# Graph attention and a routed expert layer in one program: a new order of each step on all four engines, and the low halves of the expert weights made on VectorE

## The chip, the cores and the metric

The program runs on one core of a Trainium2 chip. The time is the device time of one launch in microseconds (us), and the median of the runs is what is compared. The engines of the core that matter here are TensorE (PE in the profile, with PEld for its weight loads), VectorE (DVE), ScalarE (ACT), GpSimd (POOL) and SyncE (SP, which here only issues DMAs). Each engine takes its own instructions strictly in the order in which they are written; between engines there are only semaphores.

## The reference

Sixteen graphs of 512 nodes with 256 channels go through one attention layer over a shared 512x512 mask, and then through a layer of 8 experts of which each node uses 2.

```python
def _L0_gnn_ref(x, W, a, beta, mask):
    h = jnp.einsum('bnc,cf->bnf', x, W)
    s1 = jnp.einsum('bnf,f->bn', h, a1)
    s2 = jnp.einsum('bnf,f->bn', h, a2)
    e = jax.nn.leaky_relu(s1[:, :, None] + s2[:, None, :], negative_slope=ALPHA)
    e = e * mask[None, :, :]
    att = jax.nn.softmax(e, axis=2)
    h_prime = jnp.einsum('bij,bjf->bif', att, h)
    return jax.nn.elu(h_prime + beta * h)

def _L0_ffn_ref(x, Wg, bg, W1, b1, W2, b2):
    logits = jnp.einsum('bsd,de->bse', x, Wg) + bg
    topk_vals, topk_idx = jax.lax.top_k(logits, K)
    ...
    act = jax.nn.silu(a) * g
    expert_out = jnp.einsum('bsef,efd->bsed', act, W2) + b2
    return jnp.einsum('bse,bsed->bsd', weights_per_expert, expert_out)

x = x + _L0_gnn_ref(_layernorm(x, axis=-1), L0_gnn_W, L0_gnn_a, L0_gnn_beta, adj)
x = x + _L0_ffn_ref(_layernorm(x, axis=-1), L0_ffn_Wg, ...)
```

## The kernel before

The program has two stages. The **graph stage** takes the 16 graphs (index `b`) through attention, the router and the write of every node's row to a table in DRAM, `expert_rows`, sorted by expert. The **expert stage** reads tiles of 256 rows from that table, runs the experts on them and adds the results to the output by indirect DMA. It starts only when all rows of the table have landed. The change doesn't touch it.

In the graph stage each engine runs the same function `graph_steps`, 20 steps (0 to 19), of which steps 6 to 13 are a loop of two steps per round. Step i works on up to five graphs at once: `G[0]` is graph i (load, transpose, projection, and one sixteenth of the expert weights), `G[1]` graph i-1 (scores), `G[2]` graph i-2 (the rest of attention), `G[3]` graph i-3 (second layernorm) and `G[4]` graph i-4 (router and scatter). Steps 0 to 3 fill this pipeline, steps 16 to 19 drain it. A graph is four tiles of 128 nodes.

What one tile goes through, with its lines: ScalarE `plus_s1` (L853) adds s1 to a row of s2 and writes `at_s`; VectorE `leaky` (L1021), `scores` (L1033, mask and row maximum) and `negate` (L1052); ScalarE `probs` (L860, exp into `pb`); TensorE `transpose_p` (L625); ScalarE `probs_t` (L867, into `pT`); TensorE `attend` (L637, into bank 7); VectorE `attended` (L1042 and L1045, into `zb`). There is one bank for `attend`, so that of a tile waits for `attended` of the tile before it.

What a graph goes through beside that: TensorE `transpose_x` (L589), `project` (L605), `spread_s2` (L616), `transpose_x1` (L649), `gate` (L662) and `ranks` (L680 to L684); VectorE `moments1` (L925, L931) of the next graph, `residual` (L988), `x1` (L1001), `moments2` (L1009, L1015), `shift2` (L995), `logits`, `maxima`, `experts`, `choices`, `one_hots` and `chosen` (L1060 to L1098), `ranked` (L1105, L1110) and `slots` (L1118 to L1126), which gives the rows of the table that the nodes go to. `ranked` and `slots` stand at another place in late steps, in which there is no `G[1]` (17 to 19). ScalarE normalises (L837), evicts the projection (L817) and makes the high halves of the weights (`whi`, L843 and L844: an f16 copy of 64 times the weight). GpSimd has per step: `zb` = beta h - 1 (L489), the second rstd (L495, L498), a scaling of the staged weights in place (L505, L506), the low halves (L514, L515: scaled weight minus high half), the first rstd of the next graph (L457, L461) and the scatter: 8 indirect DMAs of 128 rows (L528), which wait for `slots`.

The staged weights `wst1` and `wst2` have one buffer each, so SyncE loads the next sixteenth (L377, L378) only after the low halves are done (`wlo_done`). The order on each engine is written out by hand by the four `step` functions, of which those of TensorE, ScalarE and VectorE run over `t` = 0 to 3.

## Time and profile before

| | |
|---|---|
| median of 3 runs | 1018.61 us (1018.45 to 1018.61) |
| the profiled execution | 1017.02 us |
| its span, first to last instruction | 1015.3 us |
| graph stage, to the end of the last scatter | some 401 us |
| expert stage | some 612 us |
| mean granted TensorE clock | 0.937 |

All durations come from the one profiled execution. A timeline row reads: start, duration, engine, line, operation, output<-input, the number of instructions that were merged, and in brackets how long the engine had been idle before it and what ended that. An instruction of VectorE overlaps the next one by some 0.07 us at its end, so the distance from start to start is what it costs there.

### The profile page before, as it was taken

How to read it: one execution, taken by the hardware profiler on the slowest of the kernel's cores; microseconds unless marked ns; L12 is line 12 of the kernel's file. 1: busy time of each engine (PE TensorE's matmuls, PEld its weight loads, DVE VectorE, ACT ScalarE, POOL GpSimd, SP SyncE). 2: the span in 40 equal slices, each digit the busy share in tenths (PEclk: the TensorE clock that was granted, in tenths of full speed). 3: DMA queues.
4: the chain of work that ended last, by engine and by line, in shares of the span. 5: the costliest groups of instructions: out<-in, count | busy, mean ns of one | idle time of the engine just before them, and what ended most of it. 6: DMA issues, size and time to landing. Idle time of an engine off the chain costs nothing. (4 is left out here: it accounts for less than half of the span.)

```text
span 1015.3 us, 28687 instructions
## 1 busy us (share of the span) xinstructions
PE 905.9 (89%) x7082; PEld 800.5 (79%) x7083; DVE 728.1 (72%) x2381; ACT 507.2 (50%) x1092; POOL 520.8 (51%) x437
## 2 busy tenths in 40 slices
PE   4778889998898852899999999999999999999994
PEld 3667777777777752799999999999999999999994
DVE  4677888898888853477777777677777676777773
ACT  3566667777667641344444444444444444444441
POOL 5466888888888675033333333333333333333333
PEclk9898988899888975899999999999999999999997
DMA  5513544345543245043443433333344333334333
GB/s 199 167 66 126 186 165 146 135 143 177 184 166 120 84 148 188 23 64 64 65 65 63 63 66 63 62 62 62 62 65 69 64 62 62 62 63 66 63 62 37
DMA packets 53902, 98.01 MB, mean 97 GB/s; under 512 B 7984, under 2 KB 30832, under 8 KB 53744
## 3 DMA queue, kind: packets, MB, share of 16 engines
q0 software_dynamic: 26592, 35.67, 20.6%
q1 hardware_dynamic: 26864, 61.74, 19.1%
q10 hardware_dynamic: 416, 0.26, 0.1%
q8 instruction: 12, 0.20, 0.1%
q14 instruction: 18, 0.15, 0.0%
HBM read 50.94 MB, written 46.70 MB: 96 GB/s over the span
## 5 line engine op out<-in xcount | busy, mean ns | idle before, releaser
L542 POOL DMA_INDIRECT out_dram<-ys,tok x142 | 221.3, 1559 | 389.5 <-DVE ys L1226 348.5
L723 PE MATMUL bank<-xsT,w1h 128*128 128x256 f16 x2272 | 342.6, 274 | 3.3 <-DVE xsT L1177 3.3
L893 ACT ACTIVATE sil<-bank,b1T 128x256 f32<-128x256 f32 x284 | 133.9, 471 | 311.0 <-PE bank L723 294.0
L723 PEld LDWEIGHTS bank<-xsT,w1h 128*128 x2272 | 222.9, 98 | 30.4 <-issue 3.9
L1186 DVE SCALAR_TENSOR_TENSOR act<-bank,b1S,sil 128x256 f32<-128x256 f32 x284 | 134.3, 483 | 119.0 <-ACT sil L893 56.7
L723 PE MATMUL bank<-xsT,w1l 128*128 128x256 f16 x1136 | 217.6, 273 | 0.0
L637 PE MATMUL bank<-hs,pT 128*128 128x257 f32 x512 | 145.1, 433 | 35.0 <-DVE zb L1045 33.6
L528 POOL DMA_INDIRECT expert_rows<-xn,slot x128 | 139.0, 1086 | 44.9 <-issue 38.9
L736 PE MATMUL bank<-w2l,ah 128*128 x568 | 154.8, 273 | 0.0
L736 PE MATMUL bank<-w2h,ah 128*128 x568 | 154.8, 273 | 0.0
L736 PE MATMUL bank<-w2h,al 128*128 x568 | 154.8, 273 | 0.0
L637 PEld LDWEIGHTS bank<-hs,pT 128*128 128x128 f32 x512 | 105.2, 214 | 53.7 <-issue 35.6
L723 PEld LDWEIGHTS bank<-xsT,w1l 128*128 x1136 | 111.5, 98 | 13.2
L907 ACT ACTIVATE ah<-act 128x256 f16<-128x256 f32 x284 | 109.8, 413 | 20.1 <-DVE act L1186 18.5
L1213 DVE SCALAR_TENSOR_TENSOR al<-act,ah 128x256 f16<-128x256 f32 x284 | 112.5, 416 | 5.8 <-ACT ah L907 5.7
L1021 DVE SCALAR_TENSOR_TENSOR at_s<-at_s 128x512 f32<-128x512 f32 x64 | 69.3, 1082 | 37.0 <-ACT at_s L853 37.0
L867 ACT ACTIVATE pT<-bank 128x512 f32<-128x512 f32 x64 | 38.1, 595 | 70.2 <-PE bank L625 70.2
L605 PE MATMUL bank<-wxc,xT 128*128 128x258 f32 x256 | 64.5, 396 | 5.5 <-ACT hs L817 3.5
L860 ACT ACTIVATE pb<-em,nmax 128x512 f32<-128x512 f32 x64 | 46.4, 725 | 31.6 <-DVE nmax L1052 31.6
L736 PEld LDWEIGHTS bank<-w2l,ah 128*128 128x128 f16 x568 | 55.6, 98 | 6.4
L736 PEld LDWEIGHTS bank<-w2h,al 128*128 128x128 f16 x568 | 55.6, 98 | 6.4
L736 PEld LDWEIGHTS bank<-w2h,ah 128*128 128x128 f16 x568 | 55.6, 98 | 5.7
(130 smaller groups left out, 1276.7 us busy)
## 6 DMA issues: line engine op xcount, KB each, us to landing
xs<-expert_rows SPq DMA_DIRECT2D x71, 260.0 KB
xt<-in_x_dram SPq DMA_DIRECT2D x16, 512.0 KB, 4.7
wst<-in_L_ffn_W_dram SPq DMA_DIRECT2D x16, 512.0 KB
xr<-in_x_dram SPq DMA_DIRECT2D x16, 512.0 KB, 3.3
out_dram<-xr SPq DMA_DIRECT2D x16, 512.0 KB, 4.6
wst<-in_L_ffn_W_dram SPq DMA_DIRECT2D x16, 256.0 KB
expert_rows<-pad SPq DMA_DIRECT2D x9, 260.0 KB, 3.2
out_dram<-ys,tok POOLq DMA_INDIRECT x142, 3.8
```

Source lines behind the costliest of these rows:

```text
L528: pool.indirect_dma_start(out=rows_d, out_offset=bass.IndirectOffsetOnAxis(ap=slot[s][:, k * NI + n:k * NI + n + 1], axis=0), in_=xn2[s][: ...
L542: pool.indirect_dma_start(out=acc_d, out_offset=bass.IndirectOffsetOnAxis(ap=tok[s][:, j:j + 1], axis=0), in_=ys[s][:, j, :], in_offset=No ...
L605: i_ = pe.matmul(bank[3 + n % 2][:, 0:C + 2], xT[:, k, n * P:(n + 1) * P], wxc[:, k, :], start=(k == 0), stop=(k == KC - 1))
L637: i_ = pe.matmul(bank[7][:, 0:C + 1], pT[i % 2][:, j, :], hs[s][:, j, 2:C + 3], start=(j == 0), stop=(j == NI - 1))
L723: i_ = pe.matmul(o, w[:, e * KC + k, f:f + P], xsT[s][:, h * KC + k, :], start=(n_ == 0), stop=(n_ == 3 * KC - 1))
L736: i_ = pe.matmul(bank[6 + s][:, j * C:(j + 1) * C], a[s][:, k, j * P:(j + 1) * P], w[:, e * KF + k, :], start=(n_ == 0), stop=(n_ == 3 * K ...
L860: act_(pb[i % 2][:, :], em[i % 2][:, :], ACT.Exp, bias=nmax[:, i % 2, :]).then_inc(p_done, 1)
L893: act_(sil[m % 2][:, :], bank[2 + m][:, 0:T], ACT.Silu, bias=b1T[:, bass.ds(e * MT + m, 1)], scale=1.0 / (SX * SW)).then_inc(sil_done, 1)
L907: act_(ah[s][:, m, :], act[m % 2][:, :], ACT.Copy, scale=SA / (SX * SW)).then_inc(ah_done, 1)
L1021: ve.scalar_tensor_tensor(at_s[i % 2][:, :], at_s[i % 2][:, :], ALPHA, at_s[i % 2][:, :], ALU.mult, ALU.max).then_inc(lr_done, 1)
L1186: ve.scalar_tensor_tensor(act[m % 2][:, :], bank[2 + m][:, T:2 * T], b1S[:, bass.ds(e * MT + FA + m, 1)], sil[m % 2][:, :], ALU.add, ALU.m ...
L1213: ve.scalar_tensor_tensor(al[s][:, m, :], act[m % 2][:, :], SA / (SX * SW), ah[s][:, m, :], ALU.mult, ALU.subtract).then_inc(al_done, 1)
```

## The change

- GpSimd loses L505, L506, L514 and L515. VectorE gets in their place `weights_low1` and `weights_low2`: one scalar_tensor_tensor per matrix, 64 times the staged weight minus the high half, 128x1024 and 128x512, f32 and f16 in, f16 out. They stand after the third tile's `negate`, ahead of `moments1`.
- GpSimd's order becomes: second rstd, `zb`, scatter (second choices first), first rstd of the next graph. Before, the scatter was the last of the step and the first rstd stood ahead of it.
- On ScalarE `whi` is split (`whi1`, `whi2`) and stands earlier; the evictions are split too and mixed otherwise with the exponentials.
- On TensorE `transpose_p` goes ahead of `attend` in the first three tiles, `project` is split in four, and the first `attend` of `G[1]`, `spread_s2`, the second `transpose_p` of `G[1]` and `transpose_x1` close the step.
- On VectorE `x1` and `moments2` go ahead of the first `leaky`, and `shift2` goes ahead of `ranked` in late steps as well.
- What is computed is the same.

The core of the diff (the other moved calls are told above, and the order fences below show three of them):

```diff
             def step(G):
-                if G[1]:
-                    ...
-                    pool.tensor_scalar(zb[s][:, :, :], hs[s][:, :, 2:C + 2], betat[:, 0:1], -1.0, ALU.mult, ALU.add).then_inc(bh_done, 1)
                 if G[3]:
-                    ...
-                    pool.wait_ge(whi_done, 2 * b + 2)
-                    pool.nop(nofuse=True)
-                    pool.tensor_scalar(wst1[:, :], wst1[:, :], SW, 1.0, ALU.mult, ALU.mult).then_inc(wsc_done, 1)
-                    pool.tensor_scalar(wst2[:, :, :], wst2[:, :, :], SW, 1.0, ALU.mult, ALU.mult).then_inc(wsc_done, 1)
-                    ...
-                    pool.tensor_tensor(w1l[:, b, :], wst1[:, :], w1h[:, b, :], ALU.subtract).then_inc(wlo_done, 1)
-                    pool.tensor_tensor(w2l[:, bass.ds(b * KC, KC), :], wst2[:, :, :], w2h[:, bass.ds(b * KC, KC), :], ALU.subtract).then_inc(wlo_done, 1)
+                    rstd2(*G[3])
+                if G[1]:
+                    scaled_h(*G[1])
+                if G[4]:
+                    scatter(*G[4], 1)
+                if G[4]:
+                    scatter(*G[4], 0)
+                if next_graph(G) and G[1]:
                     rstd1(*next_graph(G))
```

```diff
+            def weights_low1(b):
+                ve.wait_ge(whi_done, 2 * b + 1)
+                ve.nop(nofuse=True)
+                ve.scalar_tensor_tensor(w1l[:, b, :], wst1[:, :], SW, w1h[:, b, :], ALU.mult, ALU.subtract).then_inc(wlo_done, 1)
+
+            def weights_low2(b):
+                ve.wait_ge(whi_done, 2 * b + 2)
+                ve.nop(nofuse=True)
+                ve.scalar_tensor_tensor(w2l[:, bass.ds(b * KC, KC), :], wst2[:, :, :], SW, w2h[:, bass.ds(b * KC, KC), :], ALU.mult, ALU.subtract).then_inc(wlo_done, 1)
```

GpSimd, one step of the loop, before (`ve_104`, `rs_107` belong to the second rstd, `ve_103`, `rs_106` to the first):

```order
L489 TENSOR_SCALAR zb_89<-hs_87,betat 128x1024 [waits ez_done,h_sb,rl_done]
L495 TENSOR_SCALAR ve_104<-mv_102 128x4 [waits ln2_mv]
L498 TENSOR_TENSOR rs_107<-ve_104,halfs 128x4 [waits xn2_done,ve2_done]
L505 TENSOR_SCALAR wst_62<-wst_62 128x1024 [waits whi_done]
L506 TENSOR_SCALAR wst_63<-wst_63 128x512
L514 TENSOR_TENSOR w1l<-wst_62,w1h 128x1024
L515 TENSOR_TENSOR w2l<-wst_63,w2h 128x512
L457 TENSOR_SCALAR ve_103<-mv_100 128x4 [waits ln1_mv]
L461 TENSOR_TENSOR rs_106<-ve_103,halfs 128x4 [waits h_sb]
L528 DMA expert_rows<-xn_83,slot_121 67840x260 [waits xn2_done,ed_done]
L528 DMA expert_rows<-xn_83,slot_121 67840x260 x7
```

and now:

```order
L504 TENSOR_SCALAR ve_104<-mv_102 128x4 [waits ln2_mv]
L507 TENSOR_TENSOR rs_107<-ve_104,halfs 128x4 [waits xn2_done,ve2_done]
L498 TENSOR_SCALAR zb_89<-hs_87,betat 128x1024 [waits ez_done,h_sb,rl_done]
L517 DMA expert_rows<-xn_83,slot_121 67840x260 [waits xn2_done,ed_done]
L517 DMA expert_rows<-xn_83,slot_121 67840x260 x3
L517 DMA expert_rows<-xn_83,slot_121 67840x260 [waits ed_done,slot_done,xn2_done]
L517 DMA expert_rows<-xn_83,slot_121 67840x260 x3
L456 TENSOR_SCALAR ve_103<-mv_100 128x4 [waits ln1_mv]
L460 TENSOR_TENSOR rs_106<-ve_103,halfs 128x4 [waits h_sb]
```

Four instructions are gone, and both rstds now stand between one scatter and the `zb` that comes before the next.

VectorE, the stretch of a loop step from the third tile's `scores` to `attended` of the fourth (L1033, L1114 scores; L1105, L1186 ranked), before:

```order
L1033 ISA em_93,rmax<-at_s_91,mask 128x512 [waits lr_done,p_done]
L925 BN_STATS st_99<-xt_65 128x6 [waits rs1_done]
L1052 TENSOR_SCALAR nmax<-rmax 128x1 [waits em_done]
L995 SCALAR_TENSOR_TENSOR nm_108<-mv_102,rs_107 128x4 [waits xn2_done,rs2_done]
L1105 TENSOR_REDUCE msum<-m_117 128x8 [waits m_done]
L1110 TENSOR_TENSOR rk<-oh,bank 128x64 [waits att_ps]
L1042 RECIPROCAL rinv<-bank 128x1 [waits z_done,att_ps]
L1045 SCALAR_TENSOR_TENSOR zb_88<-bank,rinv,zb_88 128x256 [waits bh_done,ri_done]
```

and now:

```order
L1114 ISA em_93,rmax<-at_s_91,mask 128x512 [waits lr_done,p_done]
L1076 SCALAR_TENSOR_TENSOR nm_108<-mv_102,rs_107 128x4 [waits xn2_done,rs2_done]
L1133 TENSOR_SCALAR nmax<-rmax 128x1 [waits em_done]
L1064 SCALAR_TENSOR_TENSOR w1l<-wst_62,w1h 128x1024
L1069 SCALAR_TENSOR_TENSOR w2l<-wst_63,w2h 128x512
L964 BN_STATS st_99<-xt_65 128x6 [waits rs1_done]
L1186 TENSOR_REDUCE msum<-m_117 128x8 [waits m_done]
L1191 TENSOR_TENSOR rk<-oh,bank 128x64 [waits att_ps]
L1123 RECIPROCAL rinv<-bank 128x1 [waits z_done,att_ps]
L1126 SCALAR_TENSOR_TENSOR zb_88<-bank,rinv,zb_88 128x256 [waits bh_done,ri_done]
```

Both weight operations stand right behind the one instruction (`nm`) that waits for GpSimd's second rstd.

TensorE, the start of a loop step (L637, L640 attend; L625, L628 transpose_p; L662, L665 gate), before:

```order
L637 MATMUL bank<-hs_86,pT_98 128x257 [waits z_done]
L625 MATMUL bank<-idf,pb_95 128x128 [waits pt_sb,p_done]
L662 MATMUL bank<-wg,x2T 128x8 [waits h_sb]
L637 MATMUL bank<-hs_86,pT_97 128x257 [waits z_done,pt_sb]
L625 MATMUL bank<-idf,pb_96 128x128 [waits pt_sb,p_done]
```

and now:

```order
L628 MATMUL bank<-idf,pb_95 128x128 [waits pt_sb]
L640 MATMUL bank<-hs_86,pT_98 128x257 [waits z_done,pt_sb]
L665 MATMUL bank<-wg,x2T 128x8 [waits h_sb]
L628 MATMUL bank<-idf,pb_96 128x128 [waits pt_sb,p_done]
L640 MATMUL bank<-hs_86,pT_97 128x257 [waits z_done,pt_sb]
```

A `transpose_p` now stands ahead of each `attend`, so that it is done while `attend` waits for VectorE.

## Rows read from the trace of the kernel before

**Rows 1.** The page, busy time, share of the span and instructions of each engine.

```profile
PE 905.9 (89%) x7082; PEld 800.5 (79%) x7083; DVE 728.1 (72%) x2381; ACT 507.2 (50%) x1092; POOL 520.8 (51%) x437
```

**Rows 2.** Busy time in two stretches: PE, PEld, DVE, ACT, POOL, clock, DMA share, GB/s.

```profile
154.00:326.00 172.00, 152.03 (x837) 130.84 (x836) 150.16 (x536) 120.62 (x224) 144.85 (x137) 0.90 0.45 156
...
400.00:1015.00 615.00, 592.34 (x5396) 532.43 (x5396) 418.96 (x1278) 259.82 (x639) 222.24 (x143) 0.98 0.38 62
```

**Rows 3.** Timeline of GpSimd through step 9 of the graph stage.

```profile
196.22 1.12 POOL L489 TENSOR_SCALAR zb<-hs,betat 128x1024 f32<-128x1024 f32 x1
197.42 0.53 POOL L495 TENSOR_SCALAR ve<-mv 128x4 f32<-128x4 f32 x1
...
199.16 1.05 POOL L505 TENSOR_SCALAR wst<-wst 128x1024 f32<-128x1024 f32 x1
...
201.04 2.13 POOL L514 TENSOR_TENSOR w1l<-wst,w1h 128x1024 f32 x1 [0.25 <-POOL wst L506]
...
204.83 0.21 POOL L457 TENSOR_SCALAR ve<-mv 128x4 f32<-128x4 f32 x1
...
206.65 1.26 POOL L528 DMA_INDIRECT expert_rows<-xn,slot  x1 [0.19 <-issue]
...
217.28 1.13 POOL L489 TENSOR_SCALAR zb<-hs,betat 128x1024 f32<-128x1024 f32 x1
```

**Rows 4.** Timeline of VectorE in the same step.

```profile
196.56 1.33 DVE L1021 SCALAR_TENSOR_TENSOR at_s<-at_s 128x512 f32<-128x512 f32 x1
...
198.71 1.40 DVE L925 BATCH_NORM_STATS2 st<-xt 128x6 f32<-128x256 f32 x4
...
201.19 0.37 DVE L931 BATCH_NORM_AGGREGATE mv<-st 128x2 f32<-128x6 f32 x4
201.48 2.24 DVE L1021 SCALAR_TENSOR_TENSOR at_s<-at_s 128x512 f32<-128x512 f32 x1
...
203.77 0.99 DVE L1120 TENSOR_TENSOR macc<-macc,msum 128x8 bf16<-128x8 bf16 x1
...
209.52 0.69 DVE L1021 SCALAR_TENSOR_TENSOR at_s<-at_s 128x512 f32<-128x512 f32 x1 [1.89 <-ACT at_s L853]
...
210.13 1.22 DVE L1001 SCALAR_TENSOR_TENSOR xr<-ez,xr 128x1024 f32<-128x1024 f32 x1
```

**Rows 5.** Page, group of the expert stage's low halves: busy, mean ns, idle before.

```profile
L1213 DVE SCALAR_TENSOR_TENSOR al<-act,ah 128x256 f16<-128x256 f32 x284 | 112.5, 416 | 5.8 <-ACT ah L907 5.7
```

**Rows 6.** Timeline of VectorE: the last instruction of `slots` in steps 4 and 15.

```profile
97.19 0.15 DVE L1126 SCALAR_TENSOR_TENSOR slot<-ixf,rkr 128x8 int32<-128x8 f32 x1
...
334.39 0.15 DVE L1126 SCALAR_TENSOR_TENSOR slot<-ixf,rkr 128x8 int32<-128x8 f32 x1
```

**Rows 7.** Who waited for whom, 154 to 326 us: total, times, longest.

```profile
PE bank L637 <- DVE zb L1045: 14.6, 8, 2.0
...
DVE at_s L1021 <- ACT at_s L853: 11.7, 8, 1.9
```

**Rows 8.** Timeline of the filling steps 3 and 4.

```profile
62.27 3.43 PE L637 MATMUL bank<-hs,pT 128*128 128x257 f32 x8 [4.89 <-DVE zb L1045]
...
71.52 1.04 POOL L505 TENSOR_SCALAR wst<-wst 128x1024 f32<-128x1024 f32 x1 [8.52 <-ACT w2h L844]
...
78.48 0.77 DVE L1021 SCALAR_TENSOR_TENSOR at_s<-at_s 128x512 f32<-128x512 f32 x1 [4.26 <-ACT at_s L853]
```

**Rows 9.** Timeline of TensorE: `attend` after a wait, and without one.

```profile
202.44 1.90 PE L637 MATMUL bank<-hs,pT 128*128 128x257 f32 x8
...
214.47 2.86 PE L637 MATMUL bank<-hs,pT 128*128 128x257 f32 x8 [1.76 <-DVE zb L1045]
```

**Rows 10.** Busy time in one slice of 1 us (columns as in rows 2).

```profile
216.00:217.00 1.00, 1.00 (x4) 0.74 (x3) 0.97 (x11) 0.00 (x0) 0.72 (x1) 0.50 0.54 187
```

**Rows 11.** Timeline of the draining steps.

```profile
399.95 0.96 POOL L528 DMA_INDIRECT expert_rows<-xn,slot  x1 [0.30 <-issue]
403.29 0.92 SPq L418 DMA_DIRECT2D xs<-expert_rows  x2
```

More of the change, by code:

```diff
@@ new lines, in step @@
+                if m := tile_at(G, 0, 1):
+                    probs(*m)
+                if G[1]:
+                    plus_s1(G[1], 1)
+                if m := tile_at(G, 0, 2):
+                    probs_t(*m)
+                if m := tile_at(G, 1, 1):
+                    probs(*m)
+                if G[1]:
+                    plus_s1(G[1], 2)
+                if G[0]:
+                    whi1(2 * G[0][0] + G[0][1])
+                if m := tile_at(G, 1, 2):
+                    probs_t(*m)
@@ new lines, in step @@
+                if G[0]:
+                    evict_xT(*G[0])
+                if G[4]:
+                    gap_exp(*G[4])
+                if G[0]:
+                    whi2(2 * G[0][0] + G[0][1])
+                if m := tile_at(G, 2, 2):
+                    probs_t(*m)
+                if G[1]:
+                    plus_s1(G[1], 3)
+                if m := tile_at(G, 2, 1):
+                    probs(*m)
+                if G[0]:
+                    evict_h(*G[0], 0)
+                if G[0]:
+                    evict_h(*G[0], 1)
@@ new lines, in step @@
+                if G[3]:
+                    normalise_x1(*G[3])
+                if G[0]:
+                    evict_h(*G[0], 2)
+                if G[0]:
+                    evict_h(*G[0], 3)
+                if m := tile_at(G, 3, 1):
+                    probs(*m)
+                if G[2]:
+                    exp_z(*G[2])
+                if m := tile_at(G, 3, 2):
+                    probs_t(*m)
+                if G[0]:
+                    plus_s1(G[0], 0)
+                if G[3]:
+                    evict_x2T(*G[3])
@@ L837, in normalise_x1, with whi1 @@
                     act_(xn2[s][:, n, 0:C], xr[s][:, n, :], ACT.Identity, bias=nm2[:, n:n + 1], scale=rs2[:, n:n + 1]).then_inc(xn2_done, 1)
-            def whi(b):
+            def whi1(b):
                 sc.wait_ge(w_in, 32 * b + 32)
@@ new lines, in step @@
+                if m := tile_at(G, 0, 4):
+                    attended(*m)
+                if G[3]:
+                    x1(*G[3])
+                if G[3]:
+                    moments2(*G[3])
+                if G[1]:
+                    leaky(G[1], 0)
+                if G[3]:
+                    moments2_end(*G[3])
+                if G[1]:
+                    scores(G[1], 0)
+                if G[1]:
+                    negate(G[1], 0)
+                if m := tile_at(G, 1, 4):
+                    attended(*m)
@@ new lines, in step @@
+                if G[4]:
+                    logits(G[4])
+                if G[4]:
+                    maxima(G[4])
+                if G[4]:
+                    experts(G[4])
+                if G[4]:
+                    choices(G[4])
+                if G[1]:
+                    leaky(G[1], 1)
+                if G[1]:
+                    scores(G[1], 1)
+                if G[4]:
+                    one_hots(G[4])
+                if G[1]:
+                    negate(G[1], 1)
+                if G[4]:
+                    chosen(G[4])
@@ new lines, in step @@
+                if m := tile_at(G, 2, 4):
+                    attended(*m)
+                if G[1]:
+                    leaky(G[1], 2)
+                if G[1]:
+                    scores(G[1], 2)
+                if G[3]:
+                    shift2(*G[3])
+                if G[4] and late(G):
+                    ranked(G[4], rank_ps[1])
+                if G[4] and late(G):
+                    slots(G[4])
+                if G[1]:
+                    negate(G[1], 2)
+                if G[0]:
+                    weights_low1(2 * G[0][0] + G[0][1])
@@ new lines, in step @@
+                if G[0]:
+                    weights_low2(2 * G[0][0] + G[0][1])
+                if next_graph(G):
+                    moments1(*next_graph(G))
+                if G[4] and not late(G):
+                    ranked(G[4], rank_ps[0])
+                if m := tile_at(G, 3, 4):
+                    attended(*m)
+                if G[4] and not late(G):
+                    slots(G[4])
+                if next_graph(G):
+                    moments1_end(*next_graph(G))
+                if G[1]:
+                    leaky(G[1], 3)
```

273 lines of the change are left out of this document (113 added, 160 removed).

## The prediction

> **What bounds the kernel now.** The page's busy shares come first: TensorE 89%, VectorE 72%, GpSimd 51% [rows 1]. They are averages over two stages. The stretch of the expert stage holds 592 of 615 us of TensorE and the change doesn't touch it, so all that follows is about the graph stage [rows 2]. There, from 154 to 326 us, TensorE, VectorE and GpSimd are busy 88%, 87% and 84% [rows 2], too close to tell the bound.
>
> The distance from step to step tells it. The last instruction of `slots` ends step 4's router work at 97.2 us and step 15's at 334.4, so a step is (334.4 - 97.2) / 11 = 21.56 us [rows 6]. GpSimd's timeline of step 9 is seamless: `zb` at 196.2, the second rstd, the weight work from 199.16 to 204.8, the first rstd, eight DMAs from 206.65, and the next step's `zb` at 217.28 [rows 3]. That is a period of 21.1 us with nothing in it but its own work and gaps of 0.2 to 0.3 us. The two others do wait in it: VectorE is idle (172 - 150.2) / 8 = 2.7 us a step [rows 2], and `attend` waits for `attended` in each of 8 steps, 14.6 us together, as `leaky` waits for `plus_s1`, 11.7 us [rows 7]. So GpSimd is the bound, and VectorE is second.
>
> **GpSimd's part.** It loses the four weight instructions, from 199.16 to 204.83, 5.7 us a step [rows 3]. What stays is 21.56 - 5.7 = 15.9 us: GpSimd alone no longer sets the step.
>
> **VectorE's part.** Added are two instructions of two SBUF inputs. None of this size mixes f32 and f16, so the nearest rows bound them: 1.22 us for 128x1024 in f32 and 0.69 for 128x512 [rows 4], and 0.42 us for 128x256 with f16 in and out [rows 5], which is the same price per element. Less the overlap of 0.07 each, that is 1.8 us a step. Removed is a stall. While GpSimd's L514 runs (201.04 to 203.17), VectorE's `leaky` takes 2.24 us instead of 0.69, and ends 0.55 us after L514; `macc`, beside L515, takes 0.99 and ends at 204.76, just before GpSimd's next instruction starts at 204.83 [rows 3, 4]. Where nothing collides `macc` is of the size of its neighbours, 0.15 [rows 6]. So 1.55 + 0.84 = 2.4 us of blocking go with L514 and L515. VectorE's busy time is 150.2 / 172 x 21.56 = 18.8 us a step [rows 2], so now 18.8 - 2.4 + 1.8 = 18.2. With some 0.5 us in which it waits for its own results (three pairs of `leaky` and `scores` now stand next to each other) it can't run a step in less than 18.7.
>
> **The circle through both.** One more path closes over a step, and it is the longest. `slots` releases the scatter; behind the scatter GpSimd now has the first rstd and then the second; that one releases `shift2` on VectorE, behind which stand both weight operations, `moments1`, `ranked`, `attended` and `slots` again. Its length:
> - scatter, first DMA to the next instruction: 217.28 - 206.65 = 10.6 in this step [rows 3]; I take 11.0, as VectorE's large two-input operations `residual` and `x1` now both fall into it;
> - first rstd 206.65 - 204.83 = 1.8, second rstd 199.16 - 197.42 = 1.7 [rows 3]; with gaps that depend on the neighbours, together 3.3;
> - `shift2`, `negate` 0.2; weights 1.8; `moments1` to `attended` 201.19 - 198.71 = 2.5 [rows 4], of which `negate` and `shift2` are 0.15; `slots` without the blocked `macc`, five short instructions, 0.45;
> - together 11.0 + 3.3 + 0.2 + 1.8 + 2.35 + 0.45 = 19.1.
> - GpSimd goes straight on from the second rstd to `zb`, 1.12 us from 196.22 on [rows 3]. It blocks VectorE as L514 does: the `leaky` of 196.56 takes 1.33 instead of 0.69 us and ends 0.55 behind it [rows 4]. VectorE does `shift2` and `negate`, 0.2 us, and then meets it with the first weight operation. As `leaky` did above, this ends after `zb`, at 0.1 + 1.12 + 1.08 = 2.3 us behind the rstd instead of 1.45: 0.85 more. So 19.95, and I take **20.0 us a step**. A step whose `shift2` waits always has this collision, which is why it doesn't heal itself.
>
> First the row (a `leaky` of 2.24 us beside L514), then the page: the Trainium skill says, in SBUF — State Buffer, Who interferes with whom, that a VectorE instruction with two SBUF inputs and a GpSimd instruction that reads SBUF exclude each other, the second blocking fully. By that rule each low half's operation could cost `zb` as much as `zb` costs it; the trace of before shows the blocking of VectorE alone at this place.
>
> The middle steps give 11 x (21.56 - 20.0) = **17 us**.
>
> **Filling.** In steps 0 to 3 there is no scatter, yet steps 3 and 4 take over 20 us as well. There GpSimd waits 8.5 us for the high halves, `attend` 4.9 us for `attended`, and `leaky` 4.3 us for `plus_s1` [rows 8]. I walked the new order through these steps with the durations above: each `attended` now stands earlier than `x1`, `moments2` and a whole `leaky` allow before, `plus_s1` of the next graph follows `spread_s2` at once, and the weight loads go out when VectorE has made the low halves of graph 0, at some 16 us. The steps come out at 14.5, 13.9 and 16.5 us, with TensorE's own work (some 14 to 15) as the limit in step 2 and VectorE's (16) in step 3, and the last `slots` instruction of step 4 at 80.5 instead of 97.2: **17 us**. This sum is the least certain: if one of the waits of rows 8 stays per step, it is 17 - 3 x 4.3 = 4.
>
> **Draining.** From `slots` of step 15 (334.4) to the end of the last scatter DMA (399.95 + 0.96) are 66.5 us [rows 6, 11]. Five scatters have to be issued in it. At 1.27 us a DMA (10.1) for three and 11 for two they take 52.3; three second rstds 4.6, one `zb` 1.2. Added is a wait: in late steps `ranked` and `slots` now stand behind `shift2`, so each of the scatters of steps 17 and 18 starts 1.1 us after the rstd; and step 16's scatter waits 2.5 us for `slots`. Together 52.3 + 5.8 + 2.2 + 2.5 + 0.7 = 63.5, so **3 us** less. The expert stage follows as before, 2.4 us behind [rows 11], and costs the same.
>
> **Edits at nothing.** Both `whi` move ahead on ScalarE; the loads of their weights start with VectorE's low halves and need to land within some 7 us instead of 12 of their issue. ScalarE has 30% of a step free [rows 2], which covers a delay of 1 or 2 us. Behind `whi1` are queued `probs_t` and the eviction that `project` waits for. A `transpose_p` ahead of `attend` costs nothing while `attend` waits for VectorE.
>
> **The sum.** 17 + 17 + 3 = 37 us; I take 36, for the gaps between engines that such a walk leaves out. The profiled execution took 1017.0 us, so 981; the median of the runs is 1.6 above it, so **982.6**.
>
> **Rivals.**
> - *The clock and TensorE's own circle.* After a wait of 1.76 us `attend` takes 2.86 instead of 1.90 us [rows 9], and the granted clock is 0.50 two us later, the lower of the levels 1.2 and 2.4 GHz [rows 10]. The new order holds `attend` of `G[1]` back until the fourth `attended`, a wait of some 1.3 us. If that brings the clock down, the run from there over `spread_s2`, both transposes, `attend` and `gate` to `logits` (7.9 us at full clock) grows by some 3 us, and with VectorE's 10.1 us from `logits` to that `attended` makes 21. For: a step with this stall had the drop. Against: the wait is shorter. Gain 37 - 11 = 26 us: 993.
> - *No collision.* If VectorE runs late enough for `zb` to be over, the circle is 19.1: 11 us more, 971. For: VectorE alone needs 18.7, so it isn't far. Against: `shift2` then waits 0.3 us, which brings the collision back.
> - *The filling doesn't shorten.* The waits of rows 8 stay; 13 us less gain, 996. If TensorE's circle comes on top, 1007.
> - *VectorE becomes the bound with its old waits.* The 2.7 us that it idles a step are waits for other engines, and may stay when it gets more work. A step is then 18.2 + 0.5 + 2.7 + 0.85 = 22.25, 0.7 us more than now: with nothing gained in the filling, 1018.6 + 8 = 1026. It decides from a step of 21.56 on. Against: `attended` and `leaky` no longer stand where their producers are late. A page speaks for it: the Trainium skill, Perfetto Trace Analysis, Optimizing Scalar/DVE Operations, says that moving work between GpSimd and VectorE might not help, since they share a port. The blocked rows above agree that they do.
> - *The change does nothing for time*, because something common to both orders sets the step: 1018.6. The seamless row of GpSimd speaks against it.
>
> **How the numbers follow.** The forecast (20 us a step, filling shortened) gets 0.46, no collision 0.2, TensorE's circle 0.17, a filling that doesn't shorten 0.1, VectorE with its waits 0.05, no effect 0.02. The range reaches from the end of the second case with 2 us of margin, 969, to that of the fourth with margin, 1000. A measurement of this kernel tells 0.2% from no change. Faster 0.93, same 0.02, slower 0.05.
>
> **What the profile after would show.** Right: `slots` of step 4 near 80 us and steps of 20 us; GpSimd idle for some 4.5 us ahead of each scatter, and none between scatter, both rstds and `zb`; the first weight operation at 2.0 us instead of 1.2; VectorE busy over 90%. Wrong: that operation at 1.2 us in every step (no collision); `logits` waiting for `gate`, with clock 0.5 in it (TensorE's circle); `attend` still waiting 4 us in steps 2 to 4; GpSimd idle much longer than that, which would mean a bound elsewhere.

## The result, and the profile after

| | before | after |
|---|---|---|
| median | 1018.61 us | 1003.09 us (1001.65 to 1004.44) |
| ratio | | 0.9848, 95% interval 0.9831 to 0.9865 |
| profiled execution / its span | 1017.0 / 1015.3 us | 1001.65 / 999.8 us |

The kernel is faster by 15.5 us, 1.5%. Forecast were 36 us, to 982.6, with a range of 969 to 1000, so the time lies above the range. The profile page's busy times after:

```profile
PE 888.9 (89%) x7082; PEld 785.8 (79%) x7083; DVE 726.8 (73%) x2413; ACT 511.5 (51%) x1092; POOL 444.1 (44%) x373
```

GpSimd lost 77 us of work against [rows 1]; VectorE is where it was. The span splits at three landmarks: the last instruction of `slots` in step 4 and in step 15, and the first load of `xs`. Those are [rows 6, 11] before, and after (timelines of VectorE and of the SyncE queue):

```profile
81.35 0.16 DVE L1207 SCALAR_TENSOR_TENSOR slot<-ixf,rkr 128x8 int32<-128x8 f32 x1
...
317.75 0.16 DVE L1207 SCALAR_TENSOR_TENSOR slot<-ixf,rkr 128x8 int32<-128x8 f32 x1
...
386.97 0.92 SPq L417 DMA_DIRECT2D xs<-expert_rows  x2
```

| part | before | after | gain | forecast |
|---|---|---|---|---|
| filling, to `slots` of step 4 | 97.19 | 81.35 | 15.8 | 17 |
| 11 middle steps | 237.20 (21.56 each) | 236.40 (21.49 each) | 0.8 | 17 |
| draining, to the load of `xs` | 68.90 | 69.22 | -0.3 | 3 |
| expert stage, to the end of the span | 612.0 | 612.8 | -0.8 | 0 |

The parts sum to 15.5. The filling came nearly as forecast; what is missing is the middle, where GpSimd was relieved of the 5.7 us a step of the four weight instructions and the step stayed as long as it was. The same stretches and waits as in [rows 2, 7], after:

```profile
154.00:326.00 172.00, 145.77 (x855) 125.22 (x854) 148.39 (x551) 122.72 (x226) 113.72 (x105) 0.95 0.43 150
...
400.00:1000.00 600.00, 584.38 (x5352) 526.40 (x5349) 419.54 (x1274) 260.41 (x635) 220.27 (x142) 0.99 0.39 62
```

```profile
POOL expert_rows L517 <- DVE slot L1207: 37.2, 8, 5.2
...
PE bank L640 <- DVE zb L1126: 21.4, 15, 3.3
...
DVE nm L1076 <- POOL rs L507: 12.1, 8, 2.3
```

No engine is seamless now: TensorE 85%, VectorE 86%, GpSimd 66% of the stretch. GpSimd waits for VectorE (`slots`, 37.2 us in 8 steps) and VectorE waits for GpSimd (the second rstd, 12.1 us in 8). Two engines that wait for each other once a step are the picture of a circle through both. TensorE's wait for `attended` grew from 14.6 to 21.4 us.

Here is one turn of it. GpSimd's timeline, with the scatter of a graph, both rstds and `zb` ("..." marks rows left out):

```profile
211.07 1.08 POOL L517 DMA_INDIRECT expert_rows<-xn,slot  x1 [5.16 <-DVE slot L1207]
212.45 1.83 POOL L517 DMA_INDIRECT expert_rows<-xn,slot  x1 [0.30 <-issue]
214.58 1.52 POOL L517 DMA_INDIRECT expert_rows<-xn,slot  x1 [0.30 <-issue]
216.41 0.96 POOL L517 DMA_INDIRECT expert_rows<-xn,slot  x1 [0.31 <-issue]
217.67 1.39 POOL L517 DMA_INDIRECT expert_rows<-xn,slot  x1 [0.30 <-issue]
...
220.63 1.38 POOL L517 DMA_INDIRECT expert_rows<-xn,slot  x1 [0.30 <-issue]
...
223.35 0.31 POOL L456 TENSOR_SCALAR ve<-mv 128x4 f32<-128x4 f32 x1
...
226.84 1.12 POOL L498 TENSOR_SCALAR zb<-hs,betat 128x1024 f32<-128x1024 f32 x1
233.02 1.08 POOL L517 DMA_INDIRECT expert_rows<-xn,slot  x1 [5.06 <-DVE slot L1207]
```

And VectorE's timeline of the same turn (L1059 `residual`, L1082 `x1`, L1090 `moments2`, L1076 `shift2`, L1064 and L1069 the low halves):

```profile
209.99 0.17 DVE L1207 SCALAR_TENSOR_TENSOR slot<-ixf,rkr 128x8 int32<-128x8 f32 x1
...
212.22 1.23 DVE L1059 SCALAR_TENSOR_TENSOR xr<-zb,xr 128x1024 f32<-128x1024 f32 x1
...
214.05 1.22 DVE L1082 SCALAR_TENSOR_TENSOR xr<-ez,xr 128x1024 f32<-128x1024 f32 x1
215.30 1.40 DVE L1090 BATCH_NORM_STATS2 st<-xr 128x6 f32<-128x256 f32 x4
...
217.53 0.69 DVE L1114 CUSTOM_DVE_ANT_0 em<-at_s,mask 128x512 f32<-128x512 f32 x1
...
226.78 0.16 DVE L1076 SCALAR_TENSOR_TENSOR nm<-mv,rs 128x4 f32<-128x4 f32 x1 [2.30 <-POOL rs L507]
...
227.07 1.97 DVE L1064 SCALAR_TENSOR_TENSOR w1l<-wst,w1h 128x1024 f32 x1
228.96 0.68 DVE L1069 SCALAR_TENSOR_TENSOR w2l<-wst,w2h 128x512 f32 x1
...
232.04 0.16 DVE L1207 SCALAR_TENSOR_TENSOR slot<-ixf,rkr 128x8 int32<-128x8 f32 x1
```

The turn is 232.04 - 209.99 = 22.05 us. Along it neither engine waits for any engine but the other: GpSimd waits for `slots` and VectorE for the second rstd. The circle is the one the prediction named; it is longer. Its four pieces are measured from start to start, so they always add up to the turn, and only their sizes say something. Here, and as the mean of the ten turns from `slots` of step 5 on:

| piece | forecast | this turn | mean of ten |
|---|---|---|---|
| `slots` to the first DMA | 0 | 211.07 - 209.99 = 1.08 | 1.02 |
| scatter, first DMA to the next instruction | 11.0 | 223.35 - 211.07 = 12.28 | 11.91 |
| both rstds, to `shift2` | 3.3 | 226.78 - 223.35 = 3.43 | 3.36 |
| `shift2`, low halves, `moments1` to `slots` | 5.65 | 232.04 - 226.78 = 5.26 | 5.12 |
| sum | 19.95 | 22.05 | 21.41 |

Two pieces were too short, by 1.0 and 0.9 us, one too long by 0.5. If this circle is the limit, it is by coincidence that a turn is nearly the old 21.56, which was GpSimd's own row of work [rows 3]. Whether the circle really binds, or only looks as if it did, is for the experiments. The rivals are TensorE with its clock, and VectorE's work with its waits.

### The profile page after: what moved, and what is told of

The parts are those of the page before. It is cut to its first block and busy times, and to the rows that moved or that the text cites. A ratio compares the mean times of both kernels' runs of the same rounds, so it can differ in the third digit from the quotient of the medians.

```text
span 999.8 us, 28733 instructions
## 1 busy us (share of the span) xinstructions
PE 888.9 (89%) x7082; PEld 785.8 (79%) x7083; DVE 726.8 (73%) x2413; ACT 511.5 (51%) x1092; POOL 444.1 (44%) x373
## 3 DMA queue, kind: packets, MB, share of 16 engines
q1 hardware_dynamic: 26864, 61.74, 19.2%
## 5 line engine op out<-in xcount | busy, mean ns | idle before, releaser
L517 POOL DMA_INDIRECT expert_rows<-xn,slot x128 | 148.7, 1161 | 104.4 <-DVE slot L1207 51.3
L640 PE MATMUL bank<-hs,pT 128*128 128x257 f32 x512 | 134.3, 408 | 37.5 <-DVE zb L1126 36.8
L640 PEld LDWEIGHTS bank<-hs,pT 128*128 128x128 f32 x512 | 97.7, 200 | 59.1 <-issue 44.7
L608 PE MATMUL bank<-wxc,xT 128*128 128x258 f32 x256 | 61.2, 392 | 4.2 <-ACT xT L838 4.2
L608 PEld LDWEIGHTS bank<-wxc,xT 128*128 128x128 f32 x256 | 48.1, 194 | 14.7 <-ACT xT L838 4.7
L711 PE MATMUL bank<-idf,xs 128*128 128x128 f32 x284 | 43.1, 275 | 16.2 <-DMA xs<-expert_rows 16.2
L1258 DVE TENSOR_TENSOR xsT<-bank,xsT 128x512 f16<-128x512 f32 x71 | 48.3, 680 | 12.2 <-ACT xsT L924 12.2
```

The costliest lines, as they stand in the source:

```text
L517: pool.indirect_dma_start(out=rows_d, out_offset=bass.IndirectOffsetOnAxis(ap=slot[s][:, k * NI + n:k * NI + n + 1], axis=0), in_=xn2[s][: ...
L608: i_ = pe.matmul(bank[3 + n % 2][:, 0:C + 2], xT[:, k, n * P:(n + 1) * P], wxc[:, k, :], start=(k == 0), stop=(k == KC - 1))
L640: i_ = pe.matmul(bank[7][:, 0:C + 1], pT[i % 2][:, j, :], hs[s][:, j, 2:C + 3], start=(j == 0), stop=(j == NI - 1))
L711: i_ = pe.transpose(bank[s][:, (k * JT + j) * P:(k * JT + j + 1) * P], xs[s][:, j, k * P:(k + 1) * P], idf[:, :])
L1258: ve.tensor_tensor(xsT[s][:, KC:2 * KC, :].rearrange("p c r -> p (c r)"), bank[s][:, :], xsT[s][:, 0:KC, :].rearrange("p c r -> p (c r)"), ...
```

## Experiments

"Step" below is (start of the last `slots` instruction of step 15 - that of step 4) / 11, as above, and "draining" goes from step 15's `slots` to the first load of `xs`. Ratios are to the kernel before, run beside each; its medians there were 1017.6 to 1018.6 us.

| kernel | median | ratio, 95% interval | `slots` step 4 | step | draining |
|---|---|---|---|---|---|
| after | 1003.09 | 0.9848 (0.9831 to 0.9865) | 81.35 | 21.49 | 69.2 |
| e1_shift2_late | 978.49 | 0.9625 (0.9601 to 0.9649) | 82.97 | 19.41 | 68.1 |
| e2_split_scatter | 980.91 | 0.9631 (0.9615 to 0.9648) | 84.35 | 19.19 | 71.9 |
| e6_both | 980.55 | 0.9651 (0.9626 to 0.9675) | 81.96 | 19.29 | 72.0 |
| e3_zb_first | 1007.72 | 0.9923 (0.9893 to 0.9953) | 81.90 | 21.87 | 70.7 |
| e8_half_residual | 990.15 | 0.9736 (0.9720 to 0.9753) | 79.71 | 20.76 | 67.0 |
| e7_slot_wait_last | 1003.55 | 0.9864 (0.9847 to 0.9880) | 82.56 | 21.60 | 70.1 |
| e10_probe | 1003.04 | 0.9855 (0.9837 to 0.9873) | 81.31 | 21.49 | 69.5 |
| e4_weights_only | 1019.83 | 1.0028 (0.9997 to 1.0060) | 92.27 | 21.75 | 72.5 |
| e5_order_only | 1014.13 | 0.9958 (0.9944 to 0.9973) | 90.23 | 21.47 | 73.1 |
| e9_spread_pairs | 974.19 | 0.9578 (0.9553 to 0.9603) | 82.66 | 19.09 | 68.0 |

### Cutting the circle on VectorE

```diff
-                if G[3]:
-                    shift2(*G[3])
...
                 if next_graph(G):
                     moments1(*next_graph(G))
+                if G[3]:
+                    shift2(*G[3])
```

> The changed kernel with one move: on VectorE, shift2 stands behind both low-half operations and moments1 instead of ahead of them. Theory (a circle through slots, the scatter's start 0.98 us, the scatter 11.9, both rstds 3.4, shift2, the low halves, moments1, attended and slots 5.3 sets the step of 21.5 us): some 3.8 us of work (low halves with their collision 2.6, moments1 1.2) leave the circle, which is then 17.8 us; the next bound is VectorE's own work, 18.7, so a step is 19.2 to 19.8 us and the time falls by 20 to 25 us against the changed kernel, to about 978 to 983 us; the first low-half operation takes 1.2 us in most steps, as zb has not begun beside it. Rival 1, TensorE's circle or its clock sets the step: nothing moves on TensorE's circle, so 21.5 us a step and 1003 +- 3. Rival 2, VectorE is the bound with its waits: 1003 +- 3 as well, with VectorE's busy time in the stretch unchanged.

Measured: 978.49 us, 24.6 below the changed kernel, steps of 19.41. Nothing else was moved, no work was taken away. VectorE no longer stands still for the second rstd while the low halves could be made. Its waits from 154 to 320 us, all that are over 0.5 us together:

```profile
DVE em L1114 <- DVE at_s L1102: 4.5, 26, 0.2
DVE nm L1076 <- POOL rs L507: 0.9, 1, 0.9
...
```

12.1 us of waiting for the second rstd have become 0.9. Both rivals wanted no change, as nothing on TensorE's circle was moved and no work was taken from VectorE. VectorE's busy time in the stretch (after, then e1) rules out its work as the limit of the changed kernel:

```profile
154.00:320.00 166.00, 140.06 (x813) 119.97 (x813) 142.53 (x534) 118.48 (x218) 108.94 (x101) 0.95 0.42 149
...
154.00:320.00 166.00, 151.10 (x903) 129.62 (x901) 153.47 (x577) 129.10 (x238) 124.94 (x110) 0.97 0.47 163
```

That is 142.53 / 166 x 21.49 = 18.5 us a step and then 17.9. The 0.5 us or so of the difference are of the size of the collision with `zb`, which is gone (the first low half takes 1.22 or 1.23 us in every step of e1); the step fell by 2.1. Both rivals are out as the bound of the step.

### Cutting it on GpSimd

GpSimd's order becomes second rstd, last four DMAs of the graph before, `zb`, first four of this graph, first rstd.

```diff
                 if G[3]:
                     rstd2(*G[3])
+                if G[4] and not (isinstance(G[4][0], int) and 2 * G[4][0] + G[4][1] == 0):
+                    q, s = G[4]
+                    scatter(q + s - 1, 1 - s, 0)
                 if G[1]:
                     scaled_h(*G[1])
                 if G[4]:
                     scatter(*G[4], 1)
-                if G[4]:
-                    scatter(*G[4], 0)
```

> The changed kernel with another order on GpSimd alone: second rstd, the last four DMAs of the previous graph's scatter, zb, the first four of this graph's, first rstd. The second rstd is then no longer behind all eight DMAs of the graph that slots has just released. Theory (the circle through both engines sets the step): rs2 is ready some 7 us into the step, VectorE no longer waits at shift2, and the step falls to the next bound: GpSimd's own 16.4 plus a wait for slots, VectorE's 18.7; about 19.5 us a step, 20 us off, some 983 us. Rival 1, TensorE's circle or its clock: 1003 +- 3. Rival 2, VectorE bound with its waits: 1003 +- 3. If the scatter of four DMAs right behind slots still waits 0.98 us for its start, that cost is one of the start of a scatter, not of its length.

Measured: 980.91, steps of 19.19. The same circle, cut at a second place on the other engine, gives the same step. The first DMA after `slots` still comes 0.97 us behind it, and a first DMA that has nothing to wait for comes 0.18 us behind the rstd (GpSimd's timeline, the first DMA of each half with the instruction ahead of it):

```profile
249.72 1.01 POOL L508 TENSOR_TENSOR rs<-ve,halfs 128x4 f32<-128x4 f32 x1
250.90 1.45 POOL L518 DMA_INDIRECT expert_rows<-xn,slot  x1 [0.18 <-issue]
...
257.19 1.12 POOL L499 TENSOR_SCALAR zb<-hs,betat 128x1024 f32<-128x1024 f32 x1
260.24 0.99 POOL L518 DMA_INDIRECT expert_rows<-xn,slot  x1 [1.93 <-ACT xn L874]
```

(`slots` started at 259.27. The profile names ScalarE's `xn` as the releaser, but the distance to `slots` is the same as in the changed kernel.) Draining is 2.7 us longer than in the changed kernel, as half a scatter is always behind, and the filling ends 3.0 us later. So the time ends a little above the first cut's.

Both cuts together:

> Both remedies together: shift2 behind moments1 on VectorE, and the halves of a scatter on either side of zb on GpSimd. Each alone brought the middle step from 21.5 to 19.4 and 19.2 us. If each removes the same circle, and what is left is VectorE's own work (it is busy in all but its waits for itself), nothing adds up: 19.1 to 19.3 us a step and 979 to 982 us. If two different circles were left, both together give up to 18.7 us a step and some 974 us.

Measured: 980.55 and steps of 19.29. The two gains don't add up, so both cuts removed the same circle, and the next bound lies elsewhere.

### Pricing the collision

```diff
-                if G[3]:
-                    rstd2(*G[3])
                 if G[1]:
                     scaled_h(*G[1])
+                if G[3]:
+                    rstd2(*G[3])
```

> The changed kernel with zb ahead of the second rstd on GpSimd, so that zb can't run beside the low halves. It prices the collision: zb enters the circle through both engines with 1.2 us, and the first low-half operation falls from 1.97 to 1.22 us, 0.75 less. Circle theory: +0.45 us a step in the middle, 11 x 0.45 = +5 us; in the draining steps zb stands in one step only, +0 to +1; so 1006 to 1010 us, with steps of 21.9. If the collision cost the 0.85 of the prediction or more and zb hid wholly elsewhere, the time would fall by 8 us or so, to 995. Rival (the circle doesn't bind): 1003 +- 1.

Measured: 1007.72, steps of 21.87. The piece from the scatter's end to `shift2` grew from 3.36 to 4.51 us (mean of the same ten turns), the piece with the low halves fell from 5.12 to 4.37: +1.15 and -0.75; the two other pieces stayed (1.02 and 11.88). VectorE's timeline:

```profile
231.50 0.17 DVE L1076 SCALAR_TENSOR_TENSOR nm<-mv,rs 128x4 f32<-128x4 f32 x1 [3.42 <-POOL rs L507]
...
231.79 1.23 DVE L1064 SCALAR_TENSOR_TENSOR w1l<-wst,w1h 128x1024 f32 x1
```

The low half takes 1.23 us instead of 1.97. So the collision is real and costs 0.75, where the prediction had 0.85. The two pieces moved by what was put down before the run (+1.2 and -0.75), and the step grew by 0.38 where +0.45 was expected. The rival in which the circle doesn't bind expected no change.

### What stretches the scatter

```diff
-                ve.scalar_tensor_tensor(xr[s][:, :, :], zb[s][:, :, :], -1.0, xr[s][:, :, :], ALU.max, ALU.add).then_inc(rl_done, 1)
+                ve.scalar_tensor_tensor(xr[s][:, 0:2, :], zb[s][:, 0:2, :], -1.0, xr[s][:, 0:2, :], ALU.max, ALU.add).then_inc(rl_done, 1)
...
-                ve.scalar_tensor_tensor(xr[s][:, :, :], ez[:, :, :], 1.0, xr[s][:, :, :], ALU.min, ALU.add).then_inc(x1_done, 1)
+                ve.scalar_tensor_tensor(xr[s][:, 0:2, :], ez[:, 0:2, :], 1.0, xr[s][:, 0:2, :], ALU.min, ALU.add).then_inc(x1_done, 1)
```

> The changed kernel with residual and x1 on half of their columns each (128x512 instead of 128x1024); the other halves are left out of the computation. It asks what stretches the scatter from the 11.0 us of the prediction to 11.9. Theory: these two operations beside the scatter. Then their DMAs take less than 1.72 and 1.52 us, the scatter some 11.3 to 11.5 and, as VectorE has no other part in that piece of the circle, a step 0.4 to 0.6 us less: 5 to 7 us off, some 997 us. Rival 1 (the stretch comes from the many transfers, or from whatever VectorE runs there): scatter 11.9 and 1003 +- 1, though VectorE has 1.2 us less work a step. Rival 2 (VectorE's total work is the bound): 1.2 us a step less, 989.

Measured: 990.15. The number alone would fit the last rival (989), so the parts have to decide. VectorE lost 1.23 + 1.22 - 0.69 - 0.68 = 1.1 us a step, but the step fell by 0.73, to 20.76, and the scatter by 0.93, from 11.91 to 10.98 (mean of the ten turns). The step gained less than the scatter because the piece with the rstds grew by 0.15, mostly in one turn, in which VectorE had waited 1.0 us for `gate` and came to `shift2` after the rstd. The rest came from the draining (-2.2) and the filling (-1.6). So the shorter scatter is what shortened the steps; the theory was right in kind but had put 0.4 to 0.6 us for it. DMAs and VectorE side by side, first GpSimd, then VectorE:

```profile
208.63 1.29 POOL L517 DMA_INDIRECT expert_rows<-xn,slot  x1 [0.30 <-issue]
210.23 0.98 POOL L517 DMA_INDIRECT expert_rows<-xn,slot  x1 [0.31 <-issue]
```

```profile
208.39 0.69 DVE L1059 SCALAR_TENSOR_TENSOR xr<-zb,xr 128x512 f32<-128x512 f32 x1
...
209.69 0.68 DVE L1082 SCALAR_TENSOR_TENSOR xr<-ez,xr 128x512 f32<-128x512 f32 x1
```

One rule fits these and the rows of the changed kernel above. A DMA behind another DMA that starts while a VectorE operation with two SBUF inputs is running takes its 0.96 us and what is left of that operation, less some 0.13:

| DMA starts | VectorE operation, its end | left | stretch over 0.96 |
|---|---|---|---|
| 212.45 | `residual`, 213.45 | 1.00 | 0.87 |
| 214.58 | `x1`, 215.27 | 0.69 | 0.56 |
| 217.67 | `scores`, 218.22 | 0.55 | 0.43 |
| 208.63 (e8) | `residual` halved, 209.08 | 0.45 | 0.33 |
| 210.23 (e8) | `x1` halved, 210.37 | 0.14 | 0.02 |

The DMA at 216.41 starts inside `moments2`, which has one input, and takes its plain 0.96; so do the 12 others of this kernel that start beside a full `moments2` (four BN_STATS). The Trainium skill says in SBUF — State Buffer, Who interferes with whom, that a DMA seen stalled by a VectorE operation is one whose descriptors GpSimd generates, and that GpSimd lacked its port in that time. The rows agree as far as they go: these DMAs are issued by GpSimd, and VectorE's operations lengthen them. The same section of the Trainium skill tells of a probe in which `tensor_tensor` did not stall a DMA, and infers the reason. Here other operations with two SBUF inputs, `scalar_tensor_tensor` and `scores`, do stall it, by up to 0.87 us in the middle steps.

### Whose the 0.98 us are

First the order of GpSimd's three waits ahead of a scatter:

```diff
-                pool.wait_ge(slot_done, b + 1)
                 pool.wait_ge(xn2_done, NI * b + NI)
                 pool.wait_ge(ed_done, b + 1)
+                pool.wait_ge(slot_done, b + 1)
                 pool.nop(nofuse=True)
```

> The changed kernel with GpSimd's three waits ahead of a scatter in another order: the one for slots last instead of first. It asks what the 0.98 us from the start of the last slots instruction to the first DMA consists of. If they are mostly the handling of the two waits behind the one for slots, it falls to some 0.7 to 0.8 us, and the time by 11 x 0.2 to 0.3 = 2 to 3 us. If it is what the first indirect DMA needs after it is released, it stays 0.98 and the time 1003 +- 1.

Measured: 1003.55, and 1.05 us from `slots` to the first DMA (mean of ten) instead of 1.02. So the order of the three waits makes no difference that can be seen. Then a memset between the waits and the first DMA:

```diff
                 pool.nop(nofuse=True)
+                if k == 1:
+                    pool.memset(probe[:, :], 0.0).then_inc(probed, 1)
                 for n in range(NI):
```

> The changed kernel with a GpSimd memset of 128x4 between the wait for slots and the first DMA of each scatter. It asks whose the 0.98 us between the start of the last slots instruction and the first DMA are. If a released compute instruction starts as late as a released DMA, the memset begins 0.9 us behind slots and the time grows by its length, some 0.1 to 0.3 us a step, 1005 to 1008. If a compute instruction starts at once (0.2 to 0.4 us behind the start of slots) and the DMA, released ahead of it, still comes at 0.98 or up to 0.2 later, the latency is that of the first indirect DMA behind a wait, 1003 to 1006. If the DMA then follows the memset by 0.2 us only, as it follows the first rstd elsewhere, the latency can be had for less: 0.3 us a step off, about 999.

Measured: 1003.04. GpSimd's timeline, where `slots` had started at 209.93:

```profile
210.39 0.10 POOL L521 MEMSET probe<- 128x4 f32 x1 [4.54 <-DVE slot L1213]
211.10 1.08 POOL L523 DMA_INDIRECT expert_rows<-xn,slot  x1 [0.61 <-issue]
...
232.26 0.10 POOL L521 MEMSET probe<- 128x4 f32 x1 [4.34 <-issue]
232.96 1.08 POOL L523 DMA_INDIRECT expert_rows<-xn,slot  x1 [0.60 <-issue]
```

The memset starts 0.46 us behind the start of `slots`, the DMA 1.17; one turn later, with `slots` at 231.99, they are 0.27 and 0.97. The DMA keeps its distance from `slots` (0.98 and 1.08 without the memset) within 0.1 us, although the engine was at work 0.7 us earlier. So some 0.7 of the 0.98 us belong to the first indirect DMA behind a wait that was really waited for. It isn't the memset that costs them: in the last scatter, for which `slots` had started 1.8 us before the memset, the DMA follows the memset by 0.19, as it follows an rstd by 0.18 (above). GpSimd's timeline there:

```profile
375.21 0.12 POOL L521 MEMSET probe<- 128x4 f32 x1
375.52 0.97 POOL L523 DMA_INDIRECT expert_rows<-xn,slot  x1 [0.19 <-issue]
```

What GpSimd does in these 0.7 us no run shows. The trace of the kernel before had this latency too, in its draining. VectorE and GpSimd there:

```profile
353.11 0.16 DVE L1126 SCALAR_TENSOR_TENSOR slot<-ixf,rkr 128x8 int32<-128x8 f32 x1
```

```profile
354.09 2.09 POOL L528 DMA_INDIRECT expert_rows<-xn,slot  x1 [4.59 <-ACT xn L837]
```

0.98 us again, though the profile puts that wait down to ScalarE's `xn`. In the middle steps of before no scatter waited for `slots` (step 9 in [rows 3]), and so the price was not in the rows the sum was made from.

### Each part of the change alone

The low halves alone, in the order of before:

```diff
+                if G[0]:
+                    weights_low1(2 * G[0][0] + G[0][1])
+                if G[0]:
+                    weights_low2(2 * G[0][0] + G[0][1])
```

(VectorE, behind `shift2`; GpSimd's four instructions are gone.)

> One part of the change alone: the order of the kernel before on all engines, with the low halves as two operations on VectorE behind shift2 and GpSimd's four weight instructions gone. If the move of the low halves is what takes GpSimd off the bound, a step is no longer GpSimd's 21.56 but VectorE's 18.2 of work plus its own old waits of up to 2.7: 19.5 to 21.4 us a step, and the filling stays as before (its waits are of the order): 998 to 1018 us. Theory of the circle: the new order is what puts both rstds behind a scatter that waits for slots, and so this kernel's middle steps are not longer than 21.5. Rival, the filling comes from the low halves alone: the last slots instruction of step 4 near 81 us here too, else near 92 to 97.

Measured: 1019.83, not to be told from before, and steps of 21.75. Its waits, 154 to 320 us:

```profile
POOL ve L457 <- DVE mv L916: 45.8, 8, 5.9
...
DVE at_s L1019 <- ACT at_s L838: 21.3, 8, 3.1
```

GpSimd's 5.7 us come back as a wait of 5.7 us a step, for VectorE's `moments1_end`; VectorE has more work and keeps a wait for `plus_s1`, of 2.7 us a step where it was 1.5 [rows 7]. It looks like the prediction's rival of VectorE with its old waits, which gave 22.25 us a step: under the old order those waits stay, and nothing is gained. Which path closes over this step was not tried.

The new order alone, with the low halves on GpSimd between `zb` and the scatter:

> The other part alone: the new order on all engines, with the low halves in four instructions on GpSimd as before (behind zb, ahead of the scatter). GpSimd's own work is then zb 1.1, weights 5.7, scatter 11.9, rstds 3.4 and so 22.1 us a step at least, 0.6 more than now: middle steps of 22.2 to 23 us, +8 to +16 us. If the shorter filling (last slots instruction of step 4 at 81 instead of 97 us) comes from the order, it stays and the time is 1010 to 1020; if it comes from the low halves' move, it is lost, and the time is 1025 to 1035.

Measured: 1014.13. The total lies where it was expected, but by other parts. The step is 21.47 and not 22.2 or more, since a scatter seldom waits for `slots` now (GpSimd's waits, 154 to 320 us) and takes 11.3 us on average where 11.9 were put.

```profile
POOL expert_rows L530 <- DVE slot L1216: 2.0, 2, 1.0
```

The filling keeps less than half of its gain (90.23), and the draining is the longest of all (73.1). So of the filling's 15.8 us the order alone gives 7.0 and the low halves' move alone 4.9, and 4 need both.

### A faster version

On top of e1, two short instructions go between a `leaky` and its `scores` (and `chosen` ahead of `negate`):

```diff
-                if G[1]:
-                    scores(G[1], 1)
                 if G[4]:
                     one_hots(G[4])
+                if G[1]:
+                    scores(G[1], 1)
...
-                if next_graph(G):
-                    moments1_end(*next_graph(G))
                 if G[1]:
                     leaky(G[1], 3)
+                if next_graph(G):
+                    moments1_end(*next_graph(G))
                 if G[1]:
                     scores(G[1], 3)
```

> The kernel with shift2 behind moments1 (978.5 us), and in two of the four places where scores stands right behind its leaky and waits 0.17 us for it, a short instruction put between the two (one_hots, moments1_end; chosen ahead of negate). In that kernel VectorE waits for another engine nearly nowhere. If it is now bound by VectorE's own sequence, as that says, two waits of 0.17 us leave each of some 15 steps: 4 to 5 us off, about 974 us, middle steps of 19.1. If another circle sets its 19.4 us, it stays at 978.5 +- 1.

Measured: 974.19, 4.3 us off, steps of 19.09. VectorE's waits for its own `leaky`:

```profile
DVE em L1114 <- DVE at_s L1102: 1.9, 11, 0.2
```

11 of them instead of 26, and the step is shorter by the 0.3 us that this is worth. Another circle would have kept its 19.4 us. So with the circle cut VectorE's own sequence is the bound. This is the fastest kernel here, 4.2% below before and some 29 us below the changed one.

## Why the prediction missed

- **What bounds before** (GpSimd): its row is seamless, as the prediction read it. But with GpSimd relieved and two operations added to VectorE in the old order, a step took 21.75 us, so a second limit of nearly the same length stood behind it. How long that one was without the two added operations isn't shown.
- **Filling, 17 us:** right in size, 15.8. It was called the least certain term and came nearest. `attend`'s wait of 4.9 us [rows 8] is gone, the longest left in steps 2 to 4 is 2.4.
- **Middle steps, 17 us: this is the step that failed.** The gain was 0.8. The mechanism was right: the circle through both engines, with the collision, sets the step, as both cuts (19.4 and 19.2), the shifted `zb` (+0.38) and the halved operations (-0.73) show. Its length of "19.95, and I take 20.0 us a step" was mis-sized: 21.41 measured. Missing was the 1.02 us from `slots` to the first DMA: the sum put this handover at nothing, without a reason. It began with "scatter, first DMA to the next instruction" and closed at `slots` without the way between the two. And the scatter was taken as 11.0 for 11.91: the reason was named (`residual` and `x1` fall into it), but 0.4 us were put for it, where in the turn above the first of the two stretches a DMA by 0.87 and the second by 0.56. Two shorter operations, `scores` among them, stretch two more by some 0.4 each; the scatter of 10.6 [rows 3] had some such stretch in it already. Against this the piece from `shift2` to `slots`, 5.12 for 5.65, was put 0.5 too long. With 11 steps the 21.41 - 20.0 = 1.41 us are 15.5 of the 20.5 us by which the forecast missed.
- **Draining, 3 us:** -0.3. From the first DMA of each of the five scatters to the instruction behind it, or to the next scatter, it is 11.71 + 10.95 + 11.28 + 12.06 + 9.85 = 55.85 us, where 52.3 were put; what lies between them is 11.6, with 11.2 put. So the scatters are mis-sized here too, and this could be seen before: in the old trace the same five take 54.9 us. One reason is a pause of 2.13 us behind the first DMA of the fourth scatter, in the place of the usual 0.30. It stands in both traces, and its cause isn't shown. GpSimd's timeline before, then after:

```profile
382.25 0.96 POOL L528 DMA_INDIRECT expert_rows<-xn,slot  x1 [2.13 <-issue]
...
366.49 0.97 POOL L517 DMA_INDIRECT expert_rows<-xn,slot  x1 [2.13 <-issue]
```

- **Edits at nothing:** `whi`, the loads and the moved `transpose_p` show no wait that counts in the middle steps; they were not tried apart.
- **TensorE's clock and its own circle:** the premise came true, the consequence did not. In the turn above `attend` waits 3.26 us, longer than the 1.3 put, and then takes 3.77. The granted clock is 1.00 up to 231 us, while TensorE stands idle, and 0.50, the lower level, from 232 to 238 (TensorE's timeline, one slice of the windows):

```profile
231.93 3.77 PE L640 MATMUL bank<-hs,pT 128*128 128x257 f32 x8 [3.26 <-DVE zb L1126]
```

```profile
232.00:233.00 1.00, 1.00 (x3) 0.81 (x4) 1.00 (x8) 0.97 (x1) 0.00 (x0) 0.50 0.68 238
```

But `logits` waited for `gate` once in eight steps, 0.8 us; TensorE's slow run fits into the longer circle. When that circle is shorter, TensorE's limit comes near: with `residual` and `x1` halved `logits` waits four times, 3.9 us together.
- **What the profile after was to show:** of the signs named as right, `slots` of step 4 (81.35), the first weight operation (1.94 to 1.97 us in the turns with the collision), GpSimd without a wait from scatter to `zb`, and its wait ahead of each scatter (37.2 / 8 = 4.65 us for 4.5) came. The steps of 20 us and VectorE over 90% (86%) did not.
- **Shared reads in the other direction**, weighed in the prediction: where VectorE comes first, `zb` is what is blocked. In step 15 `shift2` starts at 313.85, the low half at 313.99 keeps its 1.21 us, and GpSimd's `zb` beside it takes 2.20 instead of 1.12 (GpSimd's timeline):

```profile
313.92 2.20 POOL L498 TENSOR_SCALAR zb<-hs,betat 128x1024 f32<-128x1024 f32 x1
```

So it goes both ways. The Trainium skill says in SBUF — State Buffer, Who interferes with whom, that the order of issue decides which of the two blocks; the trace agrees (0.75 us more for VectorE in one order, 1.08 for GpSimd in the other). In step 15 `zb` is off the circle: it ends at 316.12, before `slots` at 317.75 releases the scatter behind it.

## What to carry to other kernels

When work leaves the engine that sets the step, draw the circles that close over two engines. Write each as a chain of starts that ends at its own beginning, so that no handover between two of its pieces is left out. A handover that never waited in the old trace can cost more once it does (here 0.98 us), and its price may stand elsewhere in that trace, in a draining step for instance. The cure for such a circle is an order in which the instruction that waits stands behind the work that doesn't need it: moving one 0.16 us instruction gave more here (24.6 us) than the whole change (15.5). And a change in two parts need not be worth their sum: the low halves' move alone gave nothing and the new order alone 4 us here, both 15.5, and both with one line moved 40.

## What the runs showed of the hardware

- In the middle steps of the changed kernel the first indirect DMA behind a wait for VectorE starts 0.97 to 1.08 us after the start of the 0.16 us instruction that releases it. A memset in the same place starts after 0.27 to 0.46, and a DMA that needn't wait 0.18 us behind the end of the instruction before it.
- The issue of an indirect DMA that follows another is lengthened, from 0.96 us, by what is left of a VectorE operation with two SBUF inputs when it starts, less some 0.13 us; seen up to 0.87 in the middle steps. One input (`moments2`) does nothing to it.
- A VectorE operation with two SBUF inputs and GpSimd's `zb` block each other, and the later one pays: 1.97 for 1.22 us on VectorE, 2.20 for 1.12 on GpSimd.
